# Attention layer and graph-attention layer in one kernel: projections and transposes in every second chunk, the post-norm in the others, and VectorE's first masked weights of layer two ahead of its last context additions

## What was changed

It does three things. In layer 0 the q and k projections go to c = 8, 10, ... 22, the transposes to cc = 24, 26, ... 38, and the post-norm to cc = 15, 17, ... 29 between them, each group with waits on the bank's last user; ScalarE does its part of the post-norm between its two exponentials, VectorE does its part ahead of its clips, and `make_h` and `make_o` do one tile a chunk (cc 20 to 35, cc 40 to 55). The ring of x rows is loaded with all eight pairs ahead of the stacking transfers. In the last pair one output projection moves from c = 29 to c = 30. Where the layers meet, the row of head 0 is fetched once the tiles under it are free, VectorE's first weighings no longer wait for TensorE, and its last two context additions, statistics, shift and gains stand between weighings.

```diff
-    POST = 3 * NCH
+    QK, TURN, POST, NEXT_H = 8, 24, 15, 20
...
+    def every_second(c, begin, count):
+
+        k, rest = divmod(c - begin, 2)
+        return k if not rest and 0 <= k < count else None
+
+    def posts_ahead(b, cc):
+
+        return G_WO * (b - 1) + min(G_WO, (cc - POST) // 2 + 1)
...
+    early_at = {PEAK + g: g for g in range(EARLY - 1)}
+    early_at[ROWS + 1] = EARLY - 1
...
             if not first:
-                for k in range(RING):
+                for k in range(G_WO):
                     load_ring(b, k)
-            stack_behind(2 * JC * b * C_PR, j_qk1(b, first) + G_QK, b)
+            stack_behind(2 * JC * b * C_PR, j_qk1(b, first) + G_QK)
...
-            k = (ch % C_B - POST - 1) // 2
-            if b and (ch % C_B - POST) % 2 and 0 <= k < G_WO:
+            k = every_second(ch % C_B, POST + 1, G_WO)
+            if b and k is not None:
                 add_beta(b, k)
-            if pr == 1 and 20 <= c < 20 + G_WO:
-                add_bias(b, c - 20)
+            k = every_second(c, 12, G_WO)
+            if pr == 1 and k is not None:
+                add_bias(b, k)
...
-            if c // NCH == 2 and (pr == 0 or nxt):
-                k = c % NCH
+            k = every_second(c, QK, G_QK)
+            if k is not None and (pr == 0 or nxt):
...
-            if pr == 0 and 19 <= c < 25:
-                if c == 19:
+            cc = ch % C_B
+            k = every_second(cc, TURN, G_TR)
+            if k is not None and not nxt:
+                act.wait_ge(behind_ready, j_tr(b, first) + k + 1)
+                nc.scalar.activation(hT[:, k % KT, (k // KT) * IW:(k // KT + 1) * IW], pj[:], ACT.Copy,
+                                     accum_out=s.h_part[:, k % KT, k // KT:k // KT + 1]).then_inc(behind_free, 1)
+            if NEXT_H <= cc < NEXT_H + NT:
+                if cc == NEXT_H:
                     act.wait_ge(shift_ready, b + 2)
-                for t in range(3 * (c - 19), min(3 * (c - 18), NT)):
-                    make_h(t)
-            k = (ch % C_B - POST) // 2
-            if (ch % C_B - POST) % 2 == 0 and 0 <= k < G_WO and not first:
+                make_h(cc - NEXT_H)
+            if pr == 1 and NCH <= c < NCH + NT:
+                if c == NCH:
+                    act.wait_ge(o_in, 16 * b + 16)
+                    act.wait_ge(kept, b + 1)
+                make_o(c - NCH)
+
+        def norm_behind(ch):
+
+            b, pr, c = place(ch)
+            first, cc = b == 0, ch % C_B
+            k = every_second(cc, POST, G_WO)
+            if k is not None and not first:
                 if k == 0:
                     act.wait_ge(shift_o_ready, b)
-                    act.wait_ge(behind_free, j_qk1(b, first) + G_QK + 1)
                 else:
                     act.wait_ge(pair_done, G_WO * (b - 1) + k)
+                at, turned = every_second(cc - 1, QK, G_QK), every_second(cc - 1, TURN, G_TR)
+                act.wait_ge(behind_free, (j_qk1(b, first) + at if turned is None else j_tr(b, first) + turned) + 2)
                 post(k, pj[:])
...
-            if pr == 1 and c // NCH == 2:
-                k = c % NCH
-                if k == 0:
-                    act.wait_ge(o_in, 16 * b + 16)
-                    act.wait_ge(kept, b + 1)
-                make_o(2 * k)
-                make_o(2 * k + 1)
...
+            if 2 <= ch < CHUNKS:
+                norm_behind(ch - 2)
...
-            if ib == 2 and (pr == 0 or nxt):
-                dve.wait_ge(hi_ready, (2 * b + pr + 1) * G_QK + k + 1)
-                low_half(k, 1 - pr, pj[:]).then_inc(behind_free, 1)
-            if pr == 1 and ib == 1 and nxt:
-                dve.wait_ge(behind_ready, j_tr(b, first) + k + 1)
-                move_hT(k, pj[:]).then_inc(behind_free, 1)
+            g = every_second(c, QK, G_QK)
+            if g is not None and (pr == 0 or nxt):
+                dve.wait_ge(hi_ready, (2 * b + pr + 1) * G_QK + g + 1)
+                low_half(g, 1 - pr, pj[:]).then_inc(behind_free, 1)
+            g = every_second(ch % C_B, TURN, G_TR)
+            if g is not None and nxt:
+                dve.wait_ge(behind_ready, j_tr(b, first) + g + 1)
+                move_hT(g, pj[:]).then_inc(behind_free, 1)
...
+            if 3 <= ch < CHUNKS:
+                post_behind(ch - 3)
...
-                post_behind(ch - 3)
...
-        dve.wait_ge(bias_added, G_WO * B)
-        for g in range(EARLY, G_WO):
-            add_context(g, j_tail + g, tail_bank(g))
-            if g > EARLY:
+        def last_context(k):
+
+            g = EARLY + k
+            if k == 0:
+                dve.wait_ge(bias_added, G_WO * B)
+            if g < G_WO:
+                add_context(g, j_tail + g, tail_bank(g))
+            if k:
                 stats_of_o(g - 1, j_tail + g - 1)
-        stats_of_o(G_WO - 1, j_tail + G_WO - 1)
-        aggregate(2 * B)
+            if g == G_WO:
+                aggregate(2 * B)
...
-            if ib == 2 and (pr == 0 or nxt):
+            cc = ch % C_B
+            k = every_second(c, QK, G_QK)
+            if k is not None and (pr == 0 or nxt):
                 j = j_qk0(b, first) if pr else j_qk1(b, first)
+                if pr == 0 and b and cc > POST:
+                    pe.wait_ge(pair_done, posts_ahead(b, cc - 1))
                 pe.wait_ge(behind_free, j + k + 1)
                 project_qk(1 - pr, k, pj[:]).then_inc(behind_ready, 1)
-            if pr == 1 and ib == 1:
-                if k == 0 and b:
-                    pe.wait_ge(pair_done, G_WO * b)
+            k = every_second(cc, TURN, G_TR)
+            if k is not None:
+                if b:
+                    pe.wait_ge(pair_done, posts_ahead(b, cc - 1))
                 pe.wait_ge(h_ready, (b + 1) * NT + 4 * (k // KT) + 4)
                 pe.wait_ge(behind_free, j_tr(b, first) + k + 1)
                 turn_h(k, pj[:]).then_inc(behind_ready, 1)
...
+    LAST_GAINS = (6, 8, 10, 12, 13, 14, 15, 16)
...
-        sp.wait_ge(s.applied, s.all_applied)
+        sp.wait_ge(s.applied, s.all_applied - 2)
+        sp.wait_ge(s.summed, s.all_summed - 1)
         spread_s(0, (0,))
         for k in range(1, M_IN):
             load_mask(k)
+        sp.wait_ge(s.applied, s.all_applied)
         spread_s(0, (1, 2, 3))
...
-            dve.wait_ge(p_used, b * TB + n * NT + jt + 1)
+            if b or n or jt >= PB:
+                dve.wait_ge(p_used, b * TB + n * NT + jt + 1)
...
-            if i == 1:
+            if 1 <= i < 4:
+                s.last_context(i - 1)
+            if i == 5:
                 s.last_shift()
-            if i % 2 == 0 and 2 <= i <= 16:
-                s.last_gain(i // 2 - 1)
+            if i in LAST_GAINS:
+                s.last_gain(LAST_GAINS.index(i))
```

More of the change, by code:

```diff
@@ L320, in load_ring, with stack_behind @@
             sp.dma_start(xr[:, k % RING, :, :], rows_of(x, b - 1)[:, 2 * k:2 * k + 2, :]).then_inc(xr_in[k % RING], 16)
[L322 to L327, removed]
+        def stack_behind(t0, halves):
             sp.wait_ge(behind_free, halves + 1)
@@ L333, in stack_behind @@
             stack_k(slice(0, N // 2), k_begun)
-            load_pairs(3, 4)
             sp.wait_ge(scores_ready, t0 + 4 * NT)
@@ L337, in stack_behind @@
             stack_q(slice(3 * IW, N), q_stacked)
-            load_pairs(4, G_WO)
         def batch(b, first, nxt):
@@ L360, in batch @@
             if nxt:
-                stack_behind(JC * (2 * b + 1) * C_PR, j_qk0(b, first) + G_QK, 0)
+                stack_behind(JC * (2 * b + 1) * C_PR, j_qk0(b, first) + G_QK)
         sp.wait_ge(group_free, 4 + G_TR + G_QK)
@@ L539, in second_layer @@
-        def second_layer(c):
[L541 to L545, removed]
+        def second_layer(c):
             if c == SCALE + 1:
@@ L789, in second_layer @@
                                      axis=AX_X).then_inc(s.dmax_ready, 1)
-            g = c - PEAK
-            if 0 <= g < EARLY:
+            if c in early_at:
+                g = early_at[c]
                 dve.wait_ge(bias_added, G_WO * (B - 1) + g + 1)
                 add_context(g, j_tail + g)
-            if 0 < g <= EARLY:
-                stats_of_o(g - 1, j_tail + g - 1)
+            if c - 1 in early_at:
+                stats_of_o(early_at[c - 1], j_tail + early_at[c - 1])
         def post_behind(ch):
             b = ch // C_B
-            k, odd = divmod(ch % C_B - POST, 2)
-            if b and not odd and 0 <= k < G_WO:
+            k = every_second(ch % C_B, POST, G_WO)
+            if b and k is not None:
                 post(b - 1, k, pj[:]).then_inc(pair_done, 1)
@@ L869, in last_shift @@
             make_shift_o(B - 1)
-        s.last_gain, s.last_shift = last_gain, last_shift
+        s.last_context, s.last_gain, s.last_shift = last_context, last_gain, last_shift
     @block.tensor
@@ L1008, in second_layer @@
                     pe.wait_ge(s.tops_scaled, 1)
-                elif c == ROWS:
+                elif g == EARLY - 1:
```

(2 more changed lines are left out.)

## The computation

```python
# x: (8, 2048, 256), adj: (2048, 2048); 4 heads of 64
# --- layer 0: masked attention with clipped scores ---
h = relu(layernorm(x))
q, k, v = h @ Wq.T + bq, h @ Wk.T + bk, h @ Wv.T + bv         # by heads
scores = clip(q @ k.T / sqrt(64), -10, 10)
scores = where(adj == 0, -10, scores)
# softmax within each chunk of 256 keys, the chunks' results added up
ctx = sum over chunks j of softmax(scores[:, chunk j]) @ v[chunk j]
x = x + layernorm(ctx @ Wo.T + bo + h) * gamma + beta
# --- layer 1: graph attention ---
h = relu(layernorm(x)); q = h @ W
e = leaky_relu(q @ a_src + (q @ a_dst).T, 0.2)
x = x + elu(softmax(where(adj > 0, e, -9e15)) @ q)
```

## The kernel as it stood

| | before |
|---|---|
| time, median of 3 runs (lowest to highest) | 4213.24 us (4212.98 to 4213.62) |
| the profiled execution's own time / its span | 4213.07 / 4211.3 us |
| PE busy in the span | 4080.8 us (97%) |
| DVE busy | 3368.0 us (80%) |
| ACT busy | 2552.8 us (61%) |
| POOL busy | 1937.3 us (46%) |

### Its profile

The page is one execution under the profiler, slowest core; times in us unless marked ns, Lnnn a source line. Parts: engine busy times, 40 slices in busy tenths (PEclk is TensorE's granted clock), DMA queues, the critical chain, the costliest instruction groups (busy, mean ns, idle before and its releaser), DMA issues.

```text
span 4211.3 us, 110452 instructions
## 1 busy us (share of the span) xinstructions
PE 4080.8 (97%) x48149; PEld 1506.1 (36%) x48149; DVE 3368.0 (80%) x3678; ACT 2552.8 (61%) x4301; POOL 1937.3 (46%) x1104
## 2 busy tenths in 40 slices
PE   6999999999999999999999999899999999999998
PEld 2334334334333333333333334233333333333332
DVE  7776776786786786786786776989898988989898
ACT  6886887887887887787797797332323232222320
POOL 1787787686787686687687687000000000000000
PEclk9999999999999999999999999999999999999999
DMA  7012022022022022022022031312112120202020
GB/s 285 20 34 59 22 64 59 22 64 59 17 69 59 7 78 59 2 84 59 2 84 59 2 87 48 109 51 58 57 46 81 27 85 21 81 21 81 21 71 21
DMA packets 261458, 235.77 MB, mean 56 GB/s; under 512 B 141808, under 2 KB 230256, under 8 KB 254832
## 3 DMA queue, kind: packets, MB, share of 16 engines
q1 hardware_dynamic: 260976, 228.70, 18.8%
HBM read 140.31 MB, written 38.01 MB: 42 GB/s over the span
## 4 chain that ended last, share of the span: by engine, by line
PE 69%; DVE 19%; ACT 7%; issue 3%; DMA 1%; POOL 0%; SPq 0%; DVEq 0%; POOLq 0%
PE s_bank L889 24%; PE s_bank L948 15%; PE s_bank L1701 14%; DVE s_stacks L1519 8%; PE s_bank L1705 7%; DVE s_tiles L663 5%; PE s_bank L958 4%; ACT s_tiles L472 3%; PE s_bank L1644 2%; ACT s_part L496 2%; PE s_bank L1668 1%; DVE s_stats L1490 1%; DVE s_part L676 1%; PE s_bank L881 1%; DVE s_stats L624 1%
## 5 line engine op out<-in xcount | busy, mean ns | idle before, releaser
L393 POOL TENSOR_TENSOR s_tiles<-s_tiles 128x1024 f32<-128x1024 f32 x512 | 1220.3, 2383 | 688.4 <-PE s_bank L958 514.2
L1519 DVE SCALAR_TENSOR_TENSOR s_stacks<-s_tiles,s_wv,s_limit 128x2048 f32<-128x2048 f32 x512 | 1184.9, 2346 | 125.5 <-PE s_bank L1705 122.4
L472 ACT ACTIVATE s_tiles<-s_tiles 128x1024 f32<-128x1024 f32 x1024 | 1057.2, 1055 | 286.7 <-DVE s_tiles L663 272.9
L663 DVE SCALAR_TENSOR_TENSOR s_tiles<-s_bank,s_limit 128x1024 f32<-128x1024 f32 x1024 | 1201.7, 1215 | 27.5 <-PE s_bank L889 26.6
L889 PE MATMUL s_bank<-s_stacks 128*32 128x512 f16 x16384 | 985.9, 379 | 19.7 <-DVE s_tiles L663 14.9
L1701 PE MATMUL s_bank<-s_stacks,s_v 128*32 128x512 f32 x8192 | 979.7, 596 | 21.4 <-DVE s_stacks L1519 19.9
L948 PE MATMUL s_bank<-s_tiles,s_v 128*32 128x512 f32 x8192 | 972.9, 593 | 26.6 <-DVE s_part L676 19.7
L889 PEld LDWEIGHTS s_bank<-s_stacks 128*32 128x32 f16 x16384 | 448.3, 97 | 590.6 <-issue 140.9
L496 ACT ACTIVATE s_part<-s_bank 64x512 f32<-64x512 f32 x1024 | 606.5, 592 | 20.2
L676 DVE TENSOR_TENSOR s_part<-s_bank,s_part 128x512 f32<-128x512 f32 x448 | 309.0, 690 | 384.5 <-ACT s_part L496 382.9
L1329 POOL PARTITION_ALL_REDUCE s_top<-s_dmax x7 | 2.9, 408 | 1331.7 <-DVE s_dmax L1508 1164.0
(11 more groups left out here) (130 smaller groups left out, 2524.4 us busy)
## 6 DMA issues: line engine op xcount, KB each, us to landing
s_stacks<-s_stacks SPq DMA_DIRECT2D x256, 128.0 KB, 2.3
s_tiles<-s_rows SPq DMA_DIRECT2D x32, 1024.0 KB, 6.9
s_h<-x SPq DMA_DIRECT2D x32, 512.0 KB, 5.5
s_h<-x SPq DMA_DIRECT2D x8, 2048.0 KB, 9.4
s_o<-x SPq DMA_DIRECT2D x8, 2048.0 KB, 8.6
s_o<-x SPq DMA_DIRECT2D x32, 512.0 KB, 4.2
out<-s_o SPq DMA_DIRECT2D x32, 512.0 KB, 3.8
a_xr<-x SPq DMA_DIRECT2D x56, 256.0 KB, 3.3
```

The source lines that it names most:

```text
L393: nc.gpsimd.tensor_tensor(both[:, ch % 2, :, :], e[:, s, :, :], e[:, s + 1, :, :], ALU.add).then_inc(both_ready, 1)
L472: nc.scalar.activation(tile, tile, ACT.Exp, scale=float(D) ** -0.5).then_inc(p_ready, 1)
L663: nc.vector.scalar_tensor_tensor(e[:, slot(at), :, :], sc[:, 2 * (jt % 2):2 * (jt % 2) + 2, :], -EDGE, spread(limit[:, jt % NT, ib * IW:(i ...
L1519: nc.vector.scalar_tensor_tensor(p[:, jt % PB, :], r[:, n, :], q[:, n, jt:jt + 1], mask[:, jt, :], ALU.max, ALU.mult).then_inc(p_ready, 1)
```

## A guess before measuring

TensorE was taken to bound the kernel at full clock, with only its idle time to win: 4213.2 - 24 (layer 0) - 8 (where the layers meet) = 4181 us, stated as 4183 us, range 4164 to 4209.

## On the chip

The kernel needs nearly the same time, 0.26% more.

The changed kernel takes 4224.43 us (4223.82 to 4226.18) against 4213.17 us of the kernel before in the same runs: a ratio of 1.0026, 95% interval 1.0018 to 1.0035. It is 11 us slower, where 30 us less were forecast.

A forecast was written before the change was run, and what follows sets the result against it.

The forecast's parts named there:

- spreading the heavy chunks: Layer 0: pairing TensorE-heavy chunks with norm chunks and thinning h and o tiles wins 3 us a batch of idle time.
- just fits into two chunks: Layer 0: every use of the one bank hangs on a chain through ScalarE and VectorE that fits two chunks; no size.
- ScalarE's work would be about as long as TensorE's where only transposes stand: Layer 0, cc 24 to 30: ScalarE stays about as long as TensorE; no time given.
- The way to slower that the prediction named: Layer 0: TensorE waits about 1 us at twelve groups behind a norm in seven batches, 84 us; near 4232 us; slower 0.12.
- The meeting of the layers: Where the layers meet: TensorE's idle 2.96 and 6.05 us go, 3.84 stays; about 8 us won after some loss.
- The sum: Layer 0, eight batches: a little under half of TensorE's near 57 us idle time is won, 24 us in all.

## Afterwards

### Why the prediction was wrong

The main cause of the loss: the norm of the batch before, moved between projections and transposes of the one PSUM bank, put ScalarE's and VectorE's halves of it into a loop that also runs through clips, exponentials and inversions. VectorE does its half ahead of the clips, so a late norm makes a late clip, and ScalarE stood idle 1.2 to 1.7 us in each turn (two chunks) until that clip was done. With ScalarE's half behind the first of its two exponentials one turn took 10.4 to 11.0 us, where TensorE had 8.45 us of work in two chunks with a transpose and 9.46 in two with a projection. With ScalarE's half one exponential (1.06 us) earlier and nothing else different the kernel took 4185.0 us instead of 4224.4; the turns with a transpose fell from 10.41 to 9.33 us.

- **That spreading the heavy chunks wins about 3 us a batch** was right in itself: the first batch, which has no norm, fell from 307.3 to 303.9 us, and with the norm one exponential earlier each of the six full batches with one fell from 320.6 to 317.2 us, 3.4 us.
- **That the chain of each use of the bank "just fits into two chunks"** is the step that failed. I went by the operations between one projection and the next and left out what closes the chain to a loop: the next clips stand behind the norm in VectorE's order, the exponential and inversion behind those clips decide when the next denominators can be summed, and ScalarE's next logarithm and norm stand behind these in its own order. The turn was 1.3 to 2.6 us longer than TensorE's work in it. The batches with a norm lost 2.2 us each instead of winning 3, and the last one 7.5 us. (There ScalarE also copies the transposes, and a turn with one takes 11.0 us instead of 10.4; how much of the 7.5 us this is was not tried.)
- **That ScalarE's work would be about as long as TensorE's where only transposes stand** was right in size: 9.0 us in two chunks against 8.45. But it did not set the turn of 10.4 us, in which ScalarE was idle for a clip. Two tries show that order decides, with the same work: VectorE's half put back behind the clips took 4230.7 us (the projections and transposes then waited for the norm, 12.1 us in a batch), ScalarE's half put at the very start of its step took 4228.4 us (logarithm and inversion, and with them VectorE's scaling of the context, came later). Only with the norm one exponential earlier does ScalarE come near to being the limit: 18.0 of 18.7 us in two turns with a transpose.
- **The way to slower that the prediction named, the bank's chain not fitting and about 4232 us,** was the right kind, and it came to 4224. That the number was near is luck. It counted twelve projections and transposes behind a norm, and the change has eight; at its own 1 us each they make 56 us, less than the 65 us of gains that it set against them. And the waits it named, those for the norm at the bank itself, were 1.9 us a batch; 5.7 us were waits of the scores for late clips.
- **The meeting of the layers** was sized at 8 us and gave 6.0 (4208.4 against 4214.4 us with that part alone). Of TensorE's three gaps there, 2.96 us shrank to 0.41, 6.05 went and 3.84 stayed, as foreseen. What was left out: VectorE's first weighings (the masked weights of layer two) now run beside GpSimd's additions of beta, and both are slower for it; VectorE also stood idle 2.2 us ahead of the first. Which of these took the 2 us was not tried.
- **The sum** of 24 us for layer 0 was a good size for a kernel that was not the one forecast: with the norm one exponential earlier layer 0 gives 4208.4 - 4185.0 = 23.4 us.

Not tried: another place for the norm in the last batch, which still takes 1.9 us longer than before in the best of these kernels (279.2 against 277.3); less work for ScalarE in the turns with a transpose; and moving the additions of beta away from the weighings.

### What to carry to other kernels

When work of two engines is put between two uses of one buffer, write down the whole loop, with each engine's own order in it, and compare the length of a turn with the bottleneck's work in that time; busy shares do not show it (here ScalarE was busy 87% of a turn that its own wait made too long). A wait in front of an in-order engine's other work delays everything behind it, so look at what the late instruction releases next. Try the neighbouring places in each engine's order: here three places of the same two ScalarE operations gave 4185, 4224 and 4228 us.

### What the runs showed of the hardware

Here VectorE and GpSimd slowed each other down where instructions of both read two inputs from SBUF. GpSimd's additions of beta (128x512 f32; shortest, median and longest in ns), kernel before, with no weighing beside them:

```profile
L424 POOL TENSOR_TENSOR s_hT<-s_hT,a_beta x8: 1264/1267/1275, 2629.6 to 2638.2; 128x512 f32<-128x512 f32 x8
```

Changed kernel, with VectorE's weighings beside them, and those weighings (2600 to 2700 us):

```profile
L428 POOL TENSOR_TENSOR s_hT<-s_hT,a_beta x8: 1265/3322/3329, 2644.0 to 2660.8; 128x512 f32<-128x512 f32 x8
```
```profile
L1548 DVE SCALAR_TENSOR_TENSOR s_stacks<-s_tiles,s_wv,s_limit x15: 2334/2340/3365, 2644.8 to 2696.9; 128x2048 f32<-128x2048 f32 x15
```

A weighing takes up to 3.37 us instead of 2.34, an addition 3.32 instead of 1.27. The Trainium skill, "SBUF — State Buffer", Who interferes with whom, says that a VectorE instruction with two SBUF inputs contends with a GpSimd instruction that reads SBUF, and that the two engines' shared pair of ports is locked, not divided. The trace agrees: an addition takes up to 2.05 us longer, not more than a whole weighing (2.34), and a weighing up to 1.03 us longer, not more than a whole addition (1.27). How much of the 2 us missing at the meeting of the layers is due to this was not measured by itself.
